# Four graph layers with a nearest-neighbour search: more split units behind the search, and a unit and a subtraction put later

## The edit

Behind the search, every second unit is split instead of every eighth (45 units of 90 instead of 11). The unit beside tile 30, the last but one, is done behind the scores of tile 31. The remainder `G_odd_lo` of the last block but one is subtracted behind the scan for the places of tile 31 instead of ahead of it.

```diff
-SPLIT_EVERY = 8
+SPLIT_EVERY = 2
 ...
         for c in range(28):
             v = self.last_visit(c % 2, ended[c // 2], False)
-            self.beside.setdefault(min(8 + c // 3 * 4 + c % 3, NT - 1), []).append(v)
+            at = 8 + c // 3 * 4 + c % 3
+            self.beside.setdefault(at if at < NT - 2 else NT - 1, []).append(v)
 ...
             scan_values(NT - 1)
             clamp(m)
             scan_places(NT - 2)
-            last_rest(m - 1)
             new_degrees(m)
             scan_places(NT - 1)
             new_inverse(m)
+            last_rest(m - 1)
             last_rest(m)
```

## The program it belongs to

```python
h = relu(layernorm(x))
z = leaky_relu(lap_mul(A, h) @ W1 + b1)            # A = adj, degree-scaled
d2 = sq[:, None] + sq[None, :] - 2.0 * (z @ z.T)   # all pairs of rows
S = exp(-sqrt(max(d2, 0) + 1e-10) / 2)
S = where(rank of S within its row < 4, S, 0)      # four nearest
out = lap_mul(S + A, h) @ W2 + b2
x = x + out
```

## Baseline

| what | us |
|---|---|
| median of three runs (1384.71 to 1386.22) | 1385.19 |
| profiled execution: its time, its span | 1381.45, 1379.6 |
| TensorE, VectorE, ScalarE, GpSimd busy | 1328.6, 1079.0, 712.3, 136.4 |
| 128 gathers (`landing`), GpSimd busy, mean of one | 125.9, 0.984 |
| split subtraction on VectorE (`A_lo`), mean of one over the kernel | 1.220 |
| stretch 1200 to 1360: TensorE busy, of 160 | 160.0 |
| same stretch: VectorE busy, of 160 | 51.6 |

### One profiled run, no edit

One profiled execution on the slowest core, in us unless ns is written; L12 is line 12 of the kernel. 1 busy time (PEld: TensorE's weight loads), 2 busy tenths in 40 slices (PEclk: granted clock), 3 DMA queues, 4 the chain that ended last, 5 costly groups with the idle time before them and its releaser, 6 DMA issues.

```text
span 1379.6 us, 15176 instructions
## 1 busy us (share of the span) xinstructions
PE 1328.6 (96%) x5366; PEld 945.4 (69%) x5366; DVE 1079.0 (78%) x1494; ACT 712.3 (52%) x1084; POOL 136.4 (10%) x146
## 2 busy tenths in 40 slices
PE   7999999999899999999999899998999999999997
PEld 4556677778778876777877778776777777544443
DVE  7987888988999797766655898679999999623333
ACT  2322223436666577765555678556655666333332
POOL 0000000000000000000000100000000000077775
PEclk9999999999999999999999999999999999999999
DMA  9777766557876594566555889900111111699996
GB/s 340 241 254 242 226 205 203 195 183 241 308 256 226 200 351 158 198 215 223 171 193 182 306 279 335 351 1 8 54 48 52 40 52 54 215 349 363 349 360 222
DMA packets 82858, 291.46 MB, mean 211 GB/s; under 512 B 10848, under 2 KB 10976, under 8 KB 82784
## 3 DMA queue, kind: packets, MB, share of 16 engines
q1 hardware_dynamic: 78048, 280.01, 58.4%
q0 software_dynamic: 4736, 10.49, 2.4%
HBM read 286.27 MB, written 4.19 MB: 211 GB/s over the span
## 4 chain that ended last, share of the span: by engine, by line
PE 68%; DVE 28%; ACT 2%; issue 1%; DMA 0%; SPq 0%; ACTq 0%
PE ps L449 22%; PE ps L444 12%; PE ps L446 12%; PE ps L445 12%; DVE best_at L1158 9%; DVE rows_T L1154 9%; DVE A_lo L1082 5%; PE ps L519 1%; PE ps L547 1%; PE ps L482 1%; PE ps L548 1%; PE ps L488 1%; DVE hn L938 1%; PE ps L506 1%; PE ps L553 1%
## 5 line engine op out<-in xcount | busy, mean ns | idle before, releaser
L1082 DVE TENSOR_TENSOR A_lo<-ring,A_hi 128x1024 fp32r<-128x1024 f32 x335 | 398.6, 1220 | 62.9 <-ACT A_hi L659 60.5
L659 ACT ACTIVATE A_hi<-ring 128x1024 fp32r<-128x1024 f32 x335 | 345.6, 1056 | 104.6 <-PE ps L446 92.9
L444 PE MATMUL ps<-A_hi,G_odd_hi 128*128 128x512 f32 x534 | 217.8, 408 | 2.1 <-DVE A_lo L1082 2.1
L446 PE MATMUL ps<-A_hi,G_odd_lo 128*128 128x512 f32 x534 | 209.0, 391 | 0.0
L445 PE MATMUL ps<-A_lo,G_odd_hi 128*128 128x512 f32 x534 | 208.3, 390 | 0.0
L449 PE MATMUL ps<-ring,G_last 128*128 128x512 f32 x468 | 205.9, 592 | 0.0
L659 ACT ACTIVATE scores<-ps,neg_sq 128x1024 f32<-128x1024 f32 x128 | 137.6, 1112 | 53.0 <-PE ps L620 34.9
L449 PEld LDWEIGHTS ps<-ring,G_last 128*128 128x128 f32 x468 | 88.2, 190 | 99.2 <-issue 97.2
L444 PE MATMUL ps<-A_hi,G_even_hi 128*128 128x512 f32 x368 | 153.6, 417 | 0.2 <-DVE A_lo L1082 0.2
L1154 DVE MAX8 rows_T<-scores 128x8 f32<-128x4096 f32 x32 | 141.3, 4415 | 9.0 <-ACT scores L659 9.0
L446 PE MATMUL ps<-A_hi,G_even_lo 128*128 128x512 f32 x368 | 143.6, 390 | 0.0
(11 more groups left out here) (134 smaller groups left out, 1412.9 us busy)
## 6 DMA issues: line engine op xcount, KB each, us to landing
ring<-adj_t SPq DMA_DIRECT2D x524, 512.0 KB, 4.7
X<-x_rows SPq DMA_DIRECT2D x8, 256.0 KB, 7.0
scaled_rows<-G_last POOLq DMA_DIRECT2D x8, 256.0 KB, 2.7
landing<-scaled_rows,best_at POOLq DMA_INDIRECT x128, 5.2
out_rows<-X SPq DMA_DIRECT2D x8, 256.0 KB, 5.4
pack<-packed SPq DMA_DIRECT2D x1, 836.0 KB, 14.9
pack<-packed SPq DMA_DIRECT2D x1, 192.0 KB, 3.8
```

The costliest lines, as they stand in the source:

```text
L444: mm(acc, G_hi[odd][:, kb, t, :], hi, start=start, stop=False)
L446: done = mm(acc, G_lo[odd][:, kb, t, :], hi, start=False, stop=stop)
L659: return nc.scalar.activation(out_ap, in_ap, func, **k)
L1082: v_.tensor_tensor(A_lo[:, s, :, :], ring[:, s, :, :], A_hi[:, slot_of(v), :, :].bitcast(fp32), ALU.subtract).then_inc(lower_ready, 1)
```

## Measured

The kernel now needs 0.68% more time.

The changed kernel took 1392.39 us (median of nine runs, 1391.1 to 1397.2) against 1383.84 us before: a ratio of 1.0068, 95% interval 1.0055 to 1.0080, so 0.7% slower.

A forecast was written before the change was run, and what follows sets the result against it. The prediction took GpSimd's chain of gathers, no longer TensorE, to set the end: -2.3 (earlier start) + 5.8 (subtractions) - 0.5 (tail) = +3.0 us, less one for free meetings; forecast 1387 us, between 1380 and 1393.

The forecast's parts named there:

- The cost of one more subtraction: Gathers behind the search: each of 34 more VectorE subtractions of 1.23 us adds a mean 0.17 us, 5.8 us in all.
- five meetings: Gathers meeting a VectorE subtraction, read from the trace before: added 0, 0.24, 0, 0.34 and 0.27 us, mean 0.17.
- The reading of 0.27: One of five gather-subtraction meetings read from the trace before, taken to have added 0.27 us to the gather.
- One more microsecond: Taken off the +3.0 us sum, for gather-subtraction meetings that cost nothing.
- the two zeros: Two of the five gather-subtraction meetings read, each taken to have added 0 us; both in the mean of 0.17.
- The earlier start of the gathers: End of the search: moved unit cuts VectorE's 2.06 us wait, a 0.68 us subtraction leaves; first gather 2.3 us earlier.
- TensorE's gain: Ring units behind the search: 34 more split, each 0.34 us shorter; TensorE done 11.5 us early, near 1359.
- The stretch behind the last gather: Tail: gives back some 0.5 us, since ScalarE no longer comes from TensorE's last product.
- The risk from the transfers: Stretch behind the search: transfers, already busy 0.98 of the time, add risk on the slow side; no size given.

## Afterwards

### Why the prediction had the right cause and too small a size

The main cause: a VectorE subtraction with both inputs in SBUF holds a GpSimd gather that begins beside it until the subtraction ends, and the chain of 128 gathers sets the end. With 45 such subtractions beside the gathers instead of 11, the gathers took 140.5 us instead of 125.9. 34 extra subtractions that nobody uses, put into the kernel before with TensorE's work left as it was, took 1.0056 of the time of before, and the change itself 1.0068.

The prediction said that, of TensorE and the gathers, the gathers would set the end, and that the extra subtractions would hold them. Both are right. It forecast 1387 us with 1393 as the upper bound, from a sum of +3.0 us less one; the medians moved by +8.6, from 1383.84 to 1392.39 us, and the two traces by +12.7.

- **The cost of one more subtraction failed.** It was taken as 0.17 us, the mean of five meetings read from the trace of before, and 34 of them as 5.8 us. The traces give 14.6 us more for the gathers, so 0.43 for each. Five meetings were too few for an effect that is 0 or up to 1.0 us by where in the subtraction the gather begins, and the three gathers that lost most to one of the eleven subtractions of before (0.50, 0.50 and 1.02 us) were not among the five. The reading of 0.27 fits only a gather of 1.21 us that began 0.31 us ahead of a subtraction; what held it was the last rows' addition before that, also with two inputs in SBUF. Counted over all 128 gathers, the ones held beyond 1.05 us went from 12 to 36, and what they lost from 4.6 to 19.5 us. All eleven would still have given too little, 2.8 us or 0.26 each: it is chance which part of a subtraction a gather meets, and with 34 instructions of one input added, the same eleven cost 6.0. The rule that a held gather ends 0.82 us after the subtraction was there to be read in the longest gather of before, 1.96 us beside a subtraction that had begun 0.08 us ahead of it. From it comes a better price, an estimate: a gather starts every 1.24 us (0.94 and a pause of 0.30), loses what is left of the subtraction less 0.12 us (0.94 less 0.82), and if it falls anywhere in the 1.23 us alike, that is 0.50 us in the mean; 34 of them would be 17 us.
- **One more microsecond was taken off, for meetings that cost nothing.** That counted them twice: the two zeros were in the mean already.
- **The earlier start of the gathers was right:** 2.3 us were forecast, and the first gather came 2.1 us earlier, counted from the scan of tile 29's places. With the moved unit and subtraction alone, and the split of before, the kernel took 1382.72 us, only 0.999 of before (0.9981 to 1.0): then TensorE's last product sets the end again.
- **TensorE's gain was not had.** It was forecast to be done near 1359; its last product came at 1380.0. It waited 12.8 us for lower parts, since ScalarE and VectorE reach them in program order behind gathered rows that were late. It also worked 8.9 us at a granted clock of 0.50, from two of these waits on, which cost some 4.1 us (an estimate: at that level its products followed one another every 0.43 us instead of 0.23). With the moved unit and subtraction alone its last product came 2.3 us later than before. These three make some 19 of the 21 us between the two times. With the subtractions cut to 64 columns of 1024 the waits were 2.2 us, its last product came at 1362.0, and the time fell to 1375.76 us, 0.994 of before. The gain in TensorE's work is there, but the gathers held it back.
- **The stretch behind the last gather gave back 0.8 us,** and 0.5 was forecast.
- **The risk from the transfers didn't come true.** With the subtractions cut short the loads ran faster than in the changed kernel (383 against 355 GB/s from 1240 to 1280), and yet the gathers took 0.956 us in the mean, against 1.098.

The Trainium skill, "SBUF — State Buffer", section "Who interferes with whom", says that a VectorE instruction with two SBUF inputs contends with a GpSimd instruction that reads SBUF, and that one with at most one SBUF input, outside certain fast modes, doesn't. The runs agree: 34 subtractions with two inputs made the gathers 137.6 us, 34 instructions as long (1.22 us) with one input 128.4, and the times are 1.0056 and 1.0004 of before. Which access of the gather is held, no run here shows.

### What to carry to other kernels

Where GpSimd issues gathers back to back and their chain sets the end, work given to VectorE beside them isn't free even though VectorE is two thirds idle: ask how many SBUF inputs each instruction has and how long one instruction is. Look at the durations of the held instruction one by one (0.94 us alone, up to 2.00 here) rather than at a mean of a few. Cutting each subtraction in two, with more work on VectorE in all, turned this change from 1.0068 into 0.9963 of the time before.

### What the runs showed of the hardware

A gather that is held ends 0.81 to 0.83 us after the VectorE instruction that holds it, and slips in ahead of the next one even where that follows without a gap: one gather met two subtractions of 1.2 us back to back and took 1.92 us, another met four of 0.69 and took 1.37. One that begins 0.01 us ahead of a subtraction is not held and takes 0.94. An instruction for the eight largest values, 1.22 us long and with one input, holds none: 24 gathers began inside one and took 0.94 to 0.95. Nor does an addition with one input in SBUF and one in PSUM, though it writes 128x512 to SBUF (20 gathers, 0.94 to 0.95), where the same addition with both in SBUF held all 14 that began inside it (1.21 to 1.41). ScalarE's work holds none either: in the two kernels, before and after, nine gathers began inside a ScalarE instruction with nothing on VectorE beside them, and took 0.94 to 0.95.
